# Walking listed halves of 256 places in two edge stages of a graph-network kernel

## What was changed

The sort stage also lists, for the edges sorted by destination, the halves (256 places) that hold edges: 220 halves with their tile and their place among the records. The relation and the weighted-sum stage walk this list: 110 groups of two halves, each half with a sum of its own, both sums in one PSUM bank. The records are loaded by one DMA per half, whose place is read from the list into a register of SyncE. In all three stages TensorE computes a group's sum ahead of a later group's spread, and the one-hots of the two stages that spread are made four groups ahead instead of three.

```diff
+HALF = GE // 2
+HALVES = E // HALF + NT
+HALVES += -HALVES % 2
...
+class Halves:
+    def __init__(self, R):
+        self.rec, self.words, self.loc = R.rec_dst, REC, R_LOC
+        self.units, self.grain = HALVES * HALF // 128, HALF
+        self.tile_of, self.at = R.half_tile, R.half_at
...
 # sort_stage, VectorE, after the slots are ready
+                if b.halves is not None:
+                    tiles_of, places = b.halves
+                    dve.memset(moved[:, 0, :], 0.0)
+                    dve.tensor_copy(moved[:, 1, :], gid[:, 0:HALVES])
+                    dve.drain()
+                    for tile in range(NT - 1):
+                        past = half[:, 1, tile:tile + 1]
+                        dve.tensor_scalar(moved[:, 2, :], gid[:, 0:HALVES], past, half[:, 2, tile:tile + 1],
+                                          ALU.is_ge, ALU.mult)
+                        dve.scalar_tensor_tensor(out=moved[:, 0, :], in0=gid[:, 0:HALVES], scalar=past, in1=moved[:, 0, :],
+                                                 op0=ALU.is_ge, op1=ALU.add)
+                        dve.drain()
+                        dve.tensor_tensor(moved[:, 1, :], moved[:, 1, :], moved[:, 2, :], ALU.add)
+                        dve.drain()
...
 # edge_stage
-    PART = -(-groups // PARTS)
-    turns, adds = (2, 4) if side is None else (1, 2)
+    halves = isinstance(b, Halves)
+    PART = RUN if halves else -(-groups // PARTS)      # RUN = 5
+    parts = -(-groups // PART)
+    turns, adds, ahead = 1, 2, 5
+    paired = sums * width <= 512
+    def sum_of(x):
+        if paired:
+            return pa[x // sums % adds][:, x % sums * width:(x % sums + 1) * width]
+        return pa[x % adds][:, 0:width]
...
 # SyncE
-            for c in range(PARTS):
+            if halves:
+                at_reg = sp.alloc_register(f"{name}_at")
+                for x in range(groups * sums):
+                    sp.reg_load(at_reg, b.at[0:1, x:x + 1])
+                    of = sp.snap(at_reg, min_val=0, max_val=NG * GE // HALF - 1)
+                    sp.dma_start(rc[:, x * each:(x + 1) * each, :], view[:, ds(of * each, each), :])\
+                        .then_inc(rec_in[x // sums // PART], 16)
+            for c in range(0 if halves else parts):
                 at = slice(c * PART * GT, min(b.units, (c + 1) * PART * GT))
                 sp.dma_start(rc[:, at, :], view[:, at, :]).then_inc(rec_in[c], 16)
             if side is not None:
                 side.sync(sp)
...
 # TensorE: the sum of group n moved from behind the spread of group n + 2 to ahead of it
+                        if paired:
+                            if j == 0 and g >= adds:
+                                pe.wait_ge(added, (g - adds + 1) * sums)
...
 # VectorE
-            for n in range(-3, groups + 1):
+            for n in range(1 - ahead, groups + 1):
...
-                g = n + 3
+                g = n + ahead - 1
...
-                        dve.wait_ge(summed, x + 1)
-                        dve.tensor_tensor(into, into, pa[x % adds][:, 0:width], ALU.add)
+                        dve.wait_ge(summed, (g + 1) * sums if paired else x + 1)
+                        dve.tensor_tensor(into, into, sum_of(x), ALU.add)
...
-                advance(own)
+                if n >= -3:
+                    advance(own)
...
 # program
+                by_dst.halves = R.half_tile, R.half_at
...
-            relation_graph_layer(nc, R, a, by_dst)
+            relation_graph_layer(nc, R, a, Halves(R))
-            isomorphism_graph_layer(nc, R, a, by_dst)
+            isomorphism_graph_layer(nc, R, a, Halves(R))
```

More of the change, by code:

```diff
@@ L69, in __init__ @@
         self.tile_dst = sb("tile_dst", [128, NG], I32)
+        self.half_tile = sb("half_tile", [128, HALVES], I32)
+        self.half_at = sb("half_at", [128, HALVES], I32)
         self.tile_src = sb("tile_src", [128, NG], I32)
@@ L227, in __init__ @@
         self.sent = 0
+        self.halves = None
     def open(self, nc, ctx):
@@ L283, in sort_stage @@
         tot = sb("tot", [128, NT])
+        half = sb("half", [128, 3, NT])
+        halfi = sb("halfi", [128, NT], I32)
+        moved = sb("moved", [128, 3, HALVES])
         grp = sb("grp", [128, NT])
@@ L401, in _ @@
                 dve.drain()
+                if b.halves is not None:
+                    dve.tensor_scalar(halfi[:, :], tot[:, :], float(HALF - 1), None, ALU.add)
+                    dve.drain()
+                    dve.tensor_scalar(halfi[:, :], halfi[:, :], HALF.bit_length() - 1, None, ALU.arith_shift_right)
+                    dve.drain()
+                    dve.tensor_scalar(half[:, 0, :], halfi[:, :], 1.0, None, ALU.max)
+                    dve.drain()
+                    dve.tensor_tensor_scan(half[:, 1, :], one[:, :], half[:, 0, :], 0.0, ALU.mult, ALU.add)
+                    dve.scalar_tensor_tensor(out=half[:, 2, :], in0=grp[:, :], scalar=2.0, in1=half[:, 0, :],
+                                             op0=ALU.mult, op1=ALU.subtract)
                 dve.tensor_tensor_scan(endg[:, :], one[:, :], grp[:, :], 0.0, ALU.mult, ALU.add)
@@ L449, in _ @@
                 dve.drain().then_inc(b.slotted, 1)
+                if b.halves is not None:
+                    tiles_of, places = b.halves
+                    dve.memset(moved[:, 0, :], 0.0)
+                    dve.tensor_copy(moved[:, 1, :], gid[:, 0:HALVES])
+                    dve.drain()
+                    for tile in range(NT - 1):
[4 more added lines that the diff above has]
+                                                 op0=ALU.is_ge, op1=ALU.add)
+                        dve.drain()
+                        dve.tensor_tensor(moved[:, 1, :], moved[:, 1, :], moved[:, 2, :], ALU.add)
+                        dve.drain()
+                    dve.tensor_copy(tiles_of[:, :], moved[:, 0, :])
+                    dve.tensor_copy(places[:, :], moved[:, 1, :])
 def chunks_of(w, width):
@@ L623 @@
 PARTS = 4
+RUN = 5
 def advance(program):
@@ L1367, in edge_stage, with part_in @@
     wide = table.shape[1]
-    PART = -(-groups // PARTS)
-    turns, adds = (2, 4) if side is None else (1, 2)
+    halves = isinstance(b, Halves)
+    PART = RUN if halves else -(-groups // PARTS)
+    parts = -(-groups // PART)
+    def part_in(c):
+        return rec_in[c], 16 * sums * len(range(c * PART, min(groups, (c + 1) * PART))) if halves else 16
+    turns, adds, ahead = 1, 2, 5
[4 more added lines that the diff above has]
+        return pa[x % adds][:, 0:width]
     with ExitStack() as ctx:
@@ L1381, in edge_stage @@
         if spreads:
-            place = sb("place", [128, 4, GT, P], BF16)
+            place = sb("place", [128, ahead, GT, P], BF16)
             placet = sb("placet", [P, 4, GT, 128], BF16)
@@ L1395, in edge_stage @@
         pa = [ctx.enter_context(nc.psum_tensor(f"{name}_pa{k}", [P, 512], F32)) for k in range(adds)]
-        rec_in = [sem(f"rec_in{k}") for k in range(PARTS)]
+        rec_in = [sem(f"rec_in{k}") for k in range(parts)]
         got_in = [sem(f"got_in{k}") for k in range(GOTS)]
@@ L1407, in _ @@
         def _(sp):
-            view = b.rec[0:b.units * 128, :].rearrange("(p u) r -> p u r", p=128)
-            for c in range(PARTS):
+            view = b.rec[0:(NU if halves else b.units) * 128, :].rearrange("(p u) r -> p u r", p=128)
+            if halves:
[6 more added lines that the diff above has]
+            for c in range(0 if halves else parts):
                 at = slice(c * PART * GT, min(b.units, (c + 1) * PART * GT))
@@ L1413, in _ @@
                 side.sync(sp)
-            for c in range(PARTS):
-                sp.wait_ge(rec_in[c], 16)
+            for c in range(parts):
+                sp.wait_ge(*part_in(c))
         @block.gpsimd
@@ L1420, in _ @@
                 if g % PART == 0:
-                    pool.wait_ge(rec_in[g // PART], 16)
+                    pool.wait_ge(*part_in(g // PART))
                 if g >= GOTS:
@@ L1443, in _ @@
                     for j in range(GT):
-                        act.activation(placew[:, g % 3, j, :], place[:, g % 4, j, :], ACT.Copy, scale=weights[:, g % 4, j:j + 1])
+                        act.activation(placew[:, g % 3, j, :], place[:, g % ahead, j, :], ACT.Copy, scale=weights[:, g % 4, j:j + 1])
                     act.drain().then_inc(weighed, 1)
@@ L1466, in _ @@
                     for j in range(GT):
-                        last = pe.transpose(pt[g % turns][:, j * 128:(j + 1) * 128], place[:, g % 4, j, :], identb[:, :])
+                        last = pe.transpose(pt[g % turns][:, j * 128:(j + 1) * 128], place[:, g % ahead, j, :], identb[:, :])
                     last.then_inc(turned, 1)
+                g = n
+                if g >= 0:
+                    pe.wait_ge(weighed, g + 1)
+                    pe.wait_ge(*fetched(g))
+                    for j in range(GT):
+                        x = (g * GT + j) // each
+                        if paired:
```

(18 more changed lines are left out.)

## The computation

```python
# layer 1, relation stage: a mean over each pair of (relation, destination), then a product per relation
msg = x[src] * edge_weight[:, None]
seg = edge_type * N + dst
sums = jax.ops.segment_sum(msg, seg, num_segments=R * N)
cnt = jax.ops.segment_sum(jnp.ones_like(edge_weight), seg, num_segments=R * N)
h = sums / jnp.maximum(cnt, 1.0)[:, None]
out = jnp.einsum('rnc,rco->no', h.reshape(R, N, C), weight)
out = out + x @ root + bias
# layer 2, weighted sum
msgs = edge_vals[:, None] * x[edge_src]
agg = jax.ops.segment_sum(msgs, edge_dst, num_segments=N)
# layer 3, attention-like sum over src: e = exp(-leaky_relu(s[src] + t[dst]))
rowsum = jax.ops.segment_sum(e, src, num_segments=n)
h_prime = jax.ops.segment_sum(e[:, None] * h[dst], src, num_segments=n)
# each of these layers also has a "mix" part on the same nodes, added to the result
```

## Where the time went without the edit

| what | before |
|---|---|
| median of 3 runs | 6996.48 us |
| profiled execution, its own time | 6993.42 us |
| its span | 6991.4 us |
| PE busy | 4155.5 us (59%) |
| DVE busy | 3433.0 us (49%) |
| ACT busy | 1921.8 us (27%) |
| POOL busy | 3712.0 us (53%) |
| g1e gathers, 496 | 487.6 us busy, 3094.9 to 3732.3 us |
| g2e gathers, 496 | 476.5 us busy, 4250.1 to 4876.5 us |
| g3e gathers, 496 | 498.5 us busy, 5845.4 to 6537.1 us |

### One profiled run, no edit

How to read it: one execution, slowest core, us unless ns; L and a number is a source line. 1 busy time by engine, 2 the same in 40 slices (tenths; PEclk the granted TensorE clock), 3 DMA queues, 4 the chain that set the end, 5 groups by cost and what they waited for, 6 DMA issues and landing times. The chain is left out here.

```text
span 6991.4 us, 68755 instructions
## 1 busy us (share of the span) xinstructions
PE 4155.5 (59%) x17043; PEld 3007.9 (43%) x17043; DVE 3433.0 (49%) x8398; ACT 1921.8 (27%) x5018; POOL 3712.0 (53%) x3581
## 2 busy tenths in 40 slices
PE   0061466666665595577764944565459945876527
PEld 0031344444443484235553733443248834555415
DVE  6931577777777412536663035632441126552461
ACT  0000466655655121013441210000112212442201
POOL 0677677777775266027772735776024434775200
PEclk9985677777777697789886977776669978997659
DMA  1020344444444275133345413336025533334400
GB/s 40 3 69 3 108 132 132 135 130 132 129 129 107 82 213 150 73 138 102 103 103 56 124 46 102 104 105 93 16 80 189 189 106 87 101 102 81 41 22 18
DMA packets 390973, 677.40 MB, mean 97 GB/s; under 512 B 127989, under 2 KB 257180, under 8 KB 387124
## 3 DMA queue, kind: packets, MB, share of 16 engines
q0 software_dynamic: 188992, 431.92, 25.1%
q1 hardware_dynamic: 201638, 241.74, 10.5%
HBM read 591.29 MB, written 81.90 MB: 96 GB/s over the span
## 5 line engine op out<-in xcount | busy, mean ns | idle before, releaser
L1425 POOL DMA_INDIRECT g1e_got<-g_table,g1e_rc x496 | 487.6, 983 | 445.4 <-DMA g1e_rc<-rec_dst 294.6
L1666 POOL DMA_INDIRECT g0e_got<-g_table,g0e_rc x496 | 591.9, 1193 | 216.0 <-issue 138.6
L1425 POOL DMA_INDIRECT g3e_got<-g_table,g3e_rc x496 | 498.5, 1005 | 286.5 <-issue 143.6
L1668 POOL DMA_INDIRECT g0e_keyed<-g_keys,g0e_rc x496 | 543.8, 1096 | 158.3 <-issue 142.1
L1425 POOL DMA_INDIRECT g2e_got<-g_table,g2e_rc x496 | 476.5, 961 | 261.3 <-issue 147.8
L257 POOL DMA_INDIRECT rec_dst<-bydst_rc,bydst_sloti x391 | 394.1, 1008 | 294.2 <-DVEq L449 175.3
L1492 PE MATMUL g2e_pa<-g2e_got,g2e_placew 128*125 128x256 f32 x992 | 352.0, 518 | 309.7 <-issue 166.9
L1705 ACT ACTIVATE g0e_spaced<-g0e_spread 125x512 bf16<-125x512 f32 x992 | 499.1, 627 | 21.8 <-PE g0e_spread L1741 19.5
L2611 PE MATMUL f_p<-f_w2s,f_hid 128*128 128x256 f32 (+1 forms) x2176 | 493.1, 383 | 12.7 <-ACT f_hid L2631 1.7
L2600 PE MATMUL f_p<-f_xt,f_w1s 128*128 128x256 f32 (+1 forms) x2176 | 490.2, 382 | 9.2 <-DVEq L2649 5.0
L2631 ACT ACTIVATE f_hid<-f_p,f_b1s 128x256 f32<-128x256 f32 (+1 forms) x544 | 256.6, 472 | 804.0 <-PE f_p L2600 804.0
(11 more groups left out here) (652 smaller groups left out, 8123.7 us busy)
## 6 DMA issues: line engine op xcount, KB each, us to landing
f_w1s<-in_L_ffn_W SPq DMA_DIRECT2D x32, 1024.0 KB
f_w2s<-in_L_ffn_W SPq DMA_DIRECT2D x32, 1024.0 KB
g_table<-g1t_out SPq DMA_DIRECT2D x25, 1000.0 KB
f_w1s<-in_L_ffn_w SPq DMA_DIRECT2D x40, 512.0 KB
f_w2s<-in_L_ffn_w SPq DMA_DIRECT2D x40, 512.0 KB
f_results<-f_y SPq DMA_DIRECT2D x72, 256.0 KB
f_b2s<-in_L_ffn_b SPq DMA_DIRECT2D x80, 128.0 KB, 7.5
f_rows<-XN SPq DMA_DIRECT2D x3, 3125.0 KB
```

The lines of the kernel that those rows point to most:

```text
L1425: pool.indirect_dma_start(got[:, g % GOTS, j, :], None, table, bass.IndirectOffsetOnAxis(rc[:, g * GT + j, idx:idx + 1], 0))\
L1666: pool.indirect_dma_start(got[:, s, j, :], None, table, bass.IndirectOffsetOnAxis(rc[:, sl, j, R_IDX:R_IDX + 1], 0)).then_inc(got_in[s], 16)
L1668: pool.indirect_dma_start(keyed[:, s, j, :], None, keys, bass.IndirectOffsetOnAxis(rc[:, sl, j, R_KEY:R_KEY + 1], 0)).then_inc(got_in[s], 16)
```

## A guess before measuring

GpSimd's gathers were taken to set the pace, until late mixer parameters stop VectorE. Relation stage +95, weighted-sum stage +80, third stage some 10 us back: about +165 us, so 7160 us, range 7050 to 7320.

## On the chip

Change in run time: +3.4%.

The changed kernel takes 7230.97 us (median of 8 runs, 7226.36 to 7232.24), the one before 6993.99 us beside it (8 runs, 6980.03 to 7003.59): a ratio of 1.0339, 95% interval 1.0328 to 1.0351. It is slower by 237 us. The profiled executions span 7231.7 and 6991.4 us, 240.3 us apart.

The account below looks back on a forecast made before the run.

Parts of the forecast that it names:

- The main cause: Relation and weighted-sum stages: mixer parameters issued behind 220 record loads stop VectorE, then gathers; +95 and +80 us net.
- The price of an issue: SyncE's record loads: 0.88 us for one issue with its register load, 194 us for 220.
- A standstill of 160 and 144 us: Gathers stop with six buffers full until parameters land: 160 us in the relation stage, 144 in the weighted-sum stage.
- The start: Gathers of both halves stages start at about 11 us instead of 4, 7 us late in each.
- strongest way to a faster kernel: Issues cheap or overlapped (0.4 us or less), parameters before buffers fill, most of 143 us stays: about 6860 us; faster 0.15.
- the extra additions on VectorE stay beside them: Both halves stages: VectorE's extra additions run beside GpSimd's gathers, with no time added for them.
- 56 gathers fewer: Each halves stage: 496 gathers become 440, saving 72 us in relation and 71 in weighted-sum, 143 in all.
- The third stage: Third edge stage: the earlier sums may give back some 10 us of waits.

## Looking back

### Why the prediction was right, and where its terms were off

The prediction said 7160 us, 7050 to 7320, slower. Measured: 7231 us, against 6994 before.

**The main cause, which it named, holds.** SyncE issues in order. In the changed kernel the mixer's parameters stand behind 220 record loads where they stood behind four, VectorE needs the parameters at the mixer's fifth step, and behind VectorE everything stops once the six buffers of gathered rows are full. The trace shows VectorE waiting 172.1 and 168.2 us for parameters and GpSimd 152.5 and 145.7 us for buffers. SyncE needs 183.7 us for the 220 issues of the relation stage, and its next issue is the first parameter. With nothing moved but the parameters, to behind the first 20 record loads, the kernel took 6920.8 us instead of 7231.0: the order of issues costs 310 us and is more than the whole loss of 237. (The kernel before took 18 us more beside that run, so 310 is rather too small: the two ratios to it, 1.0339 and 0.9866, are 331 us apart, and the gathers of the two stages took 323 us less.)

**The price of an issue** was read at 0.88 us, from another stage's loop with a register load in front of each round. It was (3286.5 - 3103.2) / 219 = 0.84 us. A standstill of 160 and 144 us was forecast, and GpSimd's longest waits were 152.5 and 145.7 us; by the run with the parameters moved, the order costs 162 us of the gathers' time in the relation stage and 161 in the weighted-sum stage. The start was 5.2 and 5.4 us late (forecast 7 each). The prediction's strongest way to a faster kernel was that issues cost 0.4 us or less; they cost twice that.

**The step that failed is "the extra additions on VectorE stay beside them".** They were given no price. 56 gathers fewer were to bring 72 and 71 us. They brought little in the relation stage: with the parameters moved and no standstill left, its 440 gathers took 631.7 us, where 496 of them had taken 637.4. In the weighted-sum stage they took 567.8 us against 626.4. So 6 and 59 us came, and the term that was left out is 66 and 12 us, 78 in all, where 0 was forecast. (Taking only the longest wait out of the changed kernel's own trace leaves 641.6 and 582.9 us, which would make it 76 and 27 us.)

The cause is VectorE. Each group has two sums instead of one, each addition is 0.42 us with 0.64 us idle before it for its register load, 1.06 us in all, and VectorE had no such room beside the mixer. So VectorE, not GpSimd, set the pace there: 64 gathers in 100 us instead of 78. Two runs show it. With whole groups in both stages and all else of the change kept, the relation stage's gathers took 636.1 us, as before, so TensorE's new order and the deeper one-hots are not the cause. With the parameters early and the tile numbers also read into registers ahead of the drain, the idle time before an addition fell to 0.30 us, the stage's gathers from 631.7 to 570.7 us, those of the weighted-sum stage from 567.8 to 556.3, and the kernel to 6855.2 us. These gathers are 67 and 70 us shorter than in the kernel before: nearly the whole saving that was forecast is there once VectorE has the room.

The trace of before could have told it. This is its row for 3200 to 3400 us (PE, PEld, VectorE, ScalarE and GpSimd busy us and count, granted clock, DMA share, GB/s):

```profile
3200.00:3400.00 200.00, 150.16 (x780) 110.94 (x777) 136.27 (x437) 78.24 (x230) 152.47 (x157) 0.91 0.38 103
```

VectorE is busy for 136.3 of 200 us while GpSimd gathers 157 times, or 39 groups. An idle 0.64 us before each group's addition makes that 161 us, and a second addition at 1.06 us a group would make it 203 us: an estimate, but more than the stretch holds. The average over the stage hides this. VectorE waited 118.5 us for sums in it, 0.96 us a group against the 1.06 us asked, which by itself would make only some 11 us for 110 groups.

**The third stage** was to give back some 10 us and gave 30.8. GpSimd's waits for its sums fell from 50.4 to 9.9 us there. The change moved TensorE's sum ahead and made one-hots earlier; which of the two did it was not tried apart. With whole groups in the other two stages and the rest of the change kept, the gain was 27.6 us, so it does not hang on the halves.

The misses partly cancel: +78 of pace, +19 of a longer standstill (323 us against 304), -21 of the third stage, -3 of the shorter late starts. That takes the forecast of +165 to 238 us. The direction was earned by the standstill, which was priced nearly right; that the time still lay in the stated range owes something to its width, as the term left out is half as large as the whole forecast. Besides, the stretch up to the relation stage was 12.4 us longer, 10.7 of it within the first layer's attention stage, whose code did not change (its gathers took 1486.6 us before and 1497.3 after). The other stretches between the gathers are 11 us shorter in sum, which nearly makes up for it. What lengthened the attention stage is left open. It is not the listing of halves in the sort stage: those operations push the normalisation on VectorE from 347 to 380 us, but the scatter on GpSimd outlasts them, and the attention stage's first gather starts 0.9 us later (741.6 against 740.7).

In the Trainium skill, the page "DMA: Bandwidth & Descriptors", section "Rules for kernel authors", advises to coalesce many small transfers into a large one, since below 64 KB overhead is mostly what one pays. The trace agrees on the side of the issuing engine: loads of 8 KB cost 0.84 us each to issue, register load included, 183.7 us for what took 2.4 us in four loads. It does not bind by itself here. With the parameters moved, the same 220 loads stand in a kernel that is 1.3% faster than before. The same page's section "Issuing engines are not separate DMA queues" says that initiating a DMA takes a time on the sequencer that is usually small beside the transfer. For these small loads the measurement says otherwise: a load landed in a median of 1.6 us, while the DMA instruction alone took 0.33 us on SyncE, a fifth of that, and a turn of the loop with its register load 0.84 us, half of it. 220 such turns in a row are what the mixer waited for.

### What to carry to other kernels

When one load becomes many on an engine that issues in order, look at what stands behind the loop, not only at what the loop delivers: price one issue with its register load (0.84 us here), multiply, and compare the product with the time at which the first later load is needed. Issue what an engine needs at a fixed early step ahead of, or among, the many.

Work that is added "beside" the bottleneck has to be priced against the free time per turn of the engine that gets it, in the stretch where that engine is busiest, and with the idle time before each instruction counted: 0.42 us of work cost 1.06 us. If a register load is what makes that idle time, putting it before a drain that has to be waited for anyway hides part of it.

### What the runs showed of the hardware that was not expected

- A register load ahead of a VectorE addition leaves 0.63 us idle right before it. With both loads before the preceding drain 0.30 us stays, though the load itself is gone from there.
- Three loads of 2 KB, the memory keys and values of the mixer, took as long to issue as a dozen record loads: 1.61, 7.74 and 2.79 us on SyncE's queue in the run with early parameters, against 0.33 to 0.46 us for parameters of 125 to 384 KB. The time varies: in the changed kernel it was 0.98, 4.72 and 1.22 us.
- 220 loads of 8 KB beside the gathers do not slow a gather. Its median is 946 to 947 ns in both stages of every kernel here, and in the run with early parameters the gathers between 3141 and 3310 us, with the record loads beside them, took 0.96 us in the mean, against 0.98 in the same stretch of the kernel before.
